# Sparse network: four of the eight turns of the kept rows move ahead of the last up product

## The diff under test

TensorE turns the first four blocks of the kept rows of tile t - 1 between the second gate product and the second up product of tile t, and the other four behind that up product; the turn of the next rows and the down product follow. ScalarE copies the first turned bank ahead of its second silu. The last tile's turns and down product keep their order.

```diff
--- before.py
+++ after.py
@@ -684,24 +684,29 @@
                             last = pe.transpose(out[:, (2 * c + i) * P:(2 * c + i + 1) * P], ahead[:, 2 * k + i, c * P:(c + 1) * P], mem.ident[:, :])
                     last.then_inc(ahead_turned.sem, 1)
 
-                def gate_up(t):
-                    pe.wait_ge(row_moved.sem, row_moved.at(t))
-                    for n in range(2):
-                        pe.wait_ge(silued.sem, silued.at(t, n - 2))
-                        pe.wait_ge(multiplied.sem, multiplied.at(t, n - 2))
-                        for out, weight in ((gate, w.wg), (up, w.wu)):
-                            for c in range(HC):
-                                last = pe.matmul(out[n][:, :], xt[:, c, :], weight[:, c, n * N2:(n + 1) * N2], start=(c == 0), stop=(c == HC - 1))
-                        last.then_inc(gated.sem, 1)
-
-                def turn_down(t):
-                    pe.wait_ge(sparse.sem, sparse.at(t))
-                    for n in range(2):
-                        pe.wait_ge(moved.sem, moved.at(t, n - 2))
-                        for k in range(4):
-                            c = 4 * n + k
-                            last = pe.transpose(turned[n][:, k * P:(k + 1) * P], kept[:, c * P:(c + 1) * P], mem.ident[:, :])
-                        last.then_inc(turn.sem, 1)
+                def gate_of(t, n):
+                    if n == 0:
+                        pe.wait_ge(row_moved.sem, row_moved.at(t))
+                    pe.wait_ge(silued.sem, silued.at(t, n - 2))
+                    for c in range(HC):
+                        pe.matmul(gate[n][:, :], xt[:, c, :], w.wg[:, c, n * N2:(n + 1) * N2], start=(c == 0), stop=(c == HC - 1))
+
+                def up_of(t, n):
+                    pe.wait_ge(multiplied.sem, multiplied.at(t, n - 2))
+                    for c in range(HC):
+                        last = pe.matmul(up[n][:, :], xt[:, c, :], w.wu[:, c, n * N2:(n + 1) * N2], start=(c == 0), stop=(c == HC - 1))
+                    last.then_inc(gated.sem, 1)
+
+                def turn_kept(t, n):
+                    if n == 0:
+                        pe.wait_ge(sparse.sem, sparse.at(t))
+                    pe.wait_ge(moved.sem, moved.at(t, n - 2))
+                    for k in range(4):
+                        c = 4 * n + k
+                        last = pe.transpose(turned[n][:, k * P:(k + 1) * P], kept[:, c * P:(c + 1) * P], mem.ident[:, :])
+                    last.then_inc(turn.sem, 1)
+
+                def go_down(t):
                     pe.wait_ge(added.sem, added.at(t, -1))
                     for n in range(2):
                         pe.wait_ge(moved.sem, moved.at(t, n))
@@ -709,19 +714,31 @@
                             last = pe.matmul(down[:, 0:H], ht[:, c, :], w.wd[:, c, :], start=(c == 0), stop=(c == I // P - 1))
                     last.then_inc(downed.sem, 1)
 
+                def gate_up(t, kept_of=None):
+                    gate_of(t, 0)
+                    up_of(t, 0)
+                    gate_of(t, 1)
+                    if kept_of is not None:
+                        turn_kept(kept_of, 0)
+                    up_of(t, 1)
+                    if kept_of is not None:
+                        turn_kept(kept_of, 1)
+
                 turn_row(0)
                 gate_up(0)
                 turn_row(1)
                 with pe.Fori(1, B - 1) as t:
-                    gate_up(t)
+                    gate_up(t, t - 1)
                     turn_row(t + 1)
-                    turn_down(t - 1)
-                gate_up(B - 1)
-                turn_down(B - 2)
+                    go_down(t - 1)
+                gate_up(B - 1, B - 2)
+                go_down(B - 2)
                 turn_ahead(0, row_t)
                 pe.wait_ge(silued.sem, silued.at(B - 1, 0))
                 turn_ahead(1, gate[0])
-                turn_down(B - 1)
+                turn_kept(B - 1, 0)
+                turn_kept(B - 1, 1)
+                go_down(B - 1)
 
             @block.scalar
             def _(act):
@@ -739,11 +756,11 @@
                         act.wait_ge(sparse.sem, sparse.at(t, -1))
                     act.activation(size[:, n * N2:(n + 1) * N2], h[:, n * N2:(n + 1) * N2], ACT.Abs).then_inc(sized.sem, 1)
 
-                def move(t):
-                    act.wait_ge(downed.sem, downed.at(t, -1))
-                    for n in range(2):
-                        act.wait_ge(turn.sem, turn.at(t, n))
-                        act.activation(ht[:, 4 * n:4 * n + 4, :].rearrange("p c s -> p (c s)"), turned[n][:, :], ACT.Copy).then_inc(moved.sem, 1)
+                def move(t, n):
+                    if n == 0:
+                        act.wait_ge(downed.sem, downed.at(t, -1))
+                    act.wait_ge(turn.sem, turn.at(t, n))
+                    act.activation(ht[:, 4 * n:4 * n + 4, :].rearrange("p c s -> p (c s)"), turned[n][:, :], ACT.Copy).then_inc(moved.sem, 1)
 
                 def norm_row(t):
                     if not isinstance(t, int) or t >= 1:
@@ -779,20 +796,23 @@
                     norm_row(t + 1)
                     silu(t, 0)
                     sizes(t, 0)
+                    move(t - 1, 0)
                     silu(t, 1)
-                    move(t - 1)
+                    move(t - 1, 1)
                     sizes(t, 1)
                     move_row(t + 1)
                 silu(B - 1, 0)
                 sizes(B - 1, 0)
+                move(B - 2, 0)
                 silu(B - 1, 1)
-                move(B - 2)
+                move(B - 2, 1)
                 sizes(B - 1, 1)
                 for t in range(GROUP):
                     norm_ahead(t)
                 move_ahead(0, row_t)
                 move_ahead(1, gate[0])
-                move(B - 1)
+                move(B - 1, 0)
+                move(B - 1, 1)
 
             @block.vector
             def _(dve):
```

## The computation

```python
h = silu(x @ w_gate) * (x @ w_up)              # 256 -> 1024
g = h.reshape(B, S, I // 4, 4)                 # of every four values
_, idx = top_k(abs(g), 2)                      # the two largest are kept
mask = (pos == idx[..., 0:1]) | (pos == idx[..., 1:2])
h_sparse = (g * mask).reshape(B, S, I)
x = x + h_sparse @ w_down                      # 1024 -> 256
```

## The kernel as it stood

| what | value |
|---|---|
| time, median of 3 runs | 2006.19 us (2001.55 to 2006.57) |
| profiled execution, its own time | 1996.45 us |
| its span | 1994.7 us |
| sparse network in the trace | about 493 to 694 us |
| TensorE busy from 560 to 660 us (100 us) | 98.00 us |
| VectorE busy in the same stretch | 75.20 us |
| ScalarE busy in the same stretch | 34.76 us |
| granted TensorE clock in the same stretch | 1.00 |

### Its profile

How to read it: one execution, slowest core, us unless ns; L and a number is a source line. 1 busy time by engine, 2 the same in 40 slices (tenths; PEclk the granted TensorE clock), 3 DMA queues, 4 the chain that set the end, 5 groups by cost and what they waited for, 6 DMA issues and landing times. The chain is left out here.

```text
span 1994.7 us, 42500 instructions
## 1 busy us (share of the span) xinstructions
PE 1789.1 (90%) x12207; PEld 1210.3 (61%) x12216; DVE 1261.6 (63%) x4137; ACT 1028.1 (52%) x2698; POOL 729.2 (37%) x707
## 2 busy tenths in 40 slices
PE   7999999998999899859899999988997788999765
PEld 4677777776565557635566666654554455887533
DVE  5666666665777635566533433456987954777697
ACT  5555555554333355311344444436888943666586
POOL 3333333332000111557355555653320011998420
PEclk9999999999999999969999999999998899999888
DMA  9990000000000000244577777650001021222100
GB/s 313 305 278 0 0 0 0 0 0 0 0 0 0 1 1 13 72 162 157 129 163 165 170 170 172 111 114 1 1 2 66 1 70 41 48 51 58 35 22 22
DMA packets 145607, 145.55 MB, mean 73 GB/s; under 512 B 49376, under 2 KB 133568, under 8 KB 145344
## 3 DMA queue, kind: packets, MB, share of 16 engines
q1 hardware_dynamic: 122432, 113.81, 19.4%
q0 software_dynamic: 23040, 30.01, 8.4%
HBM read 137.12 MB, written 66.44 MB: 102 GB/s over the span
## 5 line engine op out<-in xcount | busy, mean ns | idle before, releaser
L1711 POOL DMA_INDIRECT expert_sums<-moe_rows_in,moe_to x128 | 198.3, 1550 | 154.0 <-DMA expert_sums<-moe_rows_in,moe_to 76.5
L1977 DVE COPY moe_ht_e<-moe_turned 128x256 f32<-128x256 f32 x128 | 54.3, 424 | 204.4 <-PE moe_turned L1792 201.7
L1784 PE MATMUL moe_gate<-moe_places,moe_xt 128*128 x512 | 175.2, 465 | 3.3 <-issue 1.9
L570 ACT ACTIVATE ga_prob<-ga_score,ga_neg_max 128x128 f32<-128x128 f32 x256 | 99.6, 390 | 125.7 <-DVE ga_neg_max L443 125.7
L2067 POOL TENSOR_TENSOR ln_rstd<-ln_var,half 128x4 f32<-128x4 f32 (+1 forms) x16 | 21.6, 1349 | 365.7 <-DVE ln_var L2063 365.7
L190 POOL TENSOR_TENSOR ga_q_inv<-ga_q_sum,half 128x4 f32<-128x4 f32 x64 | 64.5, 1008 | 224.1 <-DVE ga_q_sum L426 224.1
L3327 DVE CUSTOM_DVE_ANT_0 ctxt<-wa_score,early 128x128 f32<-128x128 f32 x512 | 110.8, 287 | 47.0 <-PE wa_score L3173 46.8
L3143 POOL TENSOR_TENSOR ctxt<-ctxt,wa_top 128x512 f32<-128x512 f32 x128 | 129.9, 1042 | 17.0 <-DVE wa_top L3327 17.0
L325 PE MATMUL ga_summed<-ga_wo,ga_out_t 128*128 128x256 f32 x512 | 121.2, 380 | 0.7 <-ACT ga_out_t L578 0.7
L1784 PEld LDWEIGHTS moe_gate<-moe_places,moe_xt 128*128 128x128 f32 x512 | 90.5, 189 | 48.3 <-issue 13.2
L249 PE MATMUL ga_proj<-early,ga_xt 128*128 128x512 f32 x252 | 118.6, 593 | 0.0
(11 more groups left out here) (491 smaller groups left out, 4700.9 us busy)
## 6 DMA issues: line engine op xcount, KB each, us to landing
moe_places<-in_L_ffn_packed SPq DMA_DIRECT2D x128, 608.0 KB
slot_x<-zeros SPq DMA_DIRECT2D x24, 1076.0 KB, 13.8
moe_rows_in<-slot_x SPq DMA_DIRECT2D x128, 134.5 KB, 2.7
wa_v<-v_ctx SPq DMA_DIRECT2D x16, 180.0 KB, 3.1
early<-in_L_xattn_Wq SPq DMA_DIRECT2D x5, 512.0 KB, 7.8
x<-in_x SPq DMA_DIRECT2D x4, 512.0 KB, 9.9
ga_wo<-in_L_xattn_Wo SPq DMA_DIRECT2D x1, 2048.0 KB, 15.5
expert_sums<-zeros SPq DMA_DIRECT2D x2, 1024.0 KB, 7.8
```

What stands on the lines that cost most here:

```text
L570: last = act.activation(prob[:, n % 2, part], score[:, n % 2, part], ACT.Exp, bias=neg_max[:, n % 2, h:h + 1], accum_out=total[:, n % 2, h ...
L1711: pool.indirect_dma_start(out=mem.sums[j % SUMS], out_offset=bass.IndirectOffsetOnAxis(ap=to[:, j:j + 1], axis=0), in_=y[:, j, :], in_offs ...
L1784: last = pe.matmul(both[j % 2][:, 0:2 * FE], xt[:, j % 2, c, :], packed[:, place, c * 2 * FE:(c + 1) * 2 * FE].rearrange("p a n -> p (a n) ...
```

## On the chip

New time over old: 0.9971, so close to no change.

| | before | after |
|---|---|---|
| time, median (20 runs each) | 2005.93 us | 2000.25 us |
| lowest to highest | 1997.68 to 2014.1 us | 1993.68 to 2007.61 us |
| ratio | | 0.9971, 95% interval 0.9957 to 0.9985 |
| profiled span | 1994.7 us | 2003.2 us |
| first product of tile 2 to that of tile 15 (13 passes) | 155.08 us | 148.98 us |

The change makes the kernel 5.8 us faster (3.0 to 8.6 us by the interval). The two profiled executions stand the other way round, 8.5 us apart: each is one draw from runs that spread over 14 to 16 us, so the whole spans say nothing here and the stage itself has to be read. Behind the stage, from the first product of the next one to the end, the profiled run of after took 1310.9 us against 1300.2 (2003.2 - 692.33, 1994.7 - 694.55), which the 20 runs do not bear out.

A forecast was written before the change was run, and what follows sets the result against it. TensorE was taken to set the pace in the middle of the sparse network's loop. Middle passes, first pass and end summed as -4 + 0.5 + 0.5 = -3 us, giving 2003 us, range 1998 to 2008.

The forecast's parts named there:

- the danger that was named: Sparse network's loop: kept rows late every pass, up product, selection, turns, up product set the pace; 0.3 us longer, 2011 us.
- The likeliest outcome: Whole kernel: a change within 0.3%, given a chance of 0.84; faster by over 0.3% had 0.11, slower 0.05.
- The copies cannot start before the silu.: Middle of the loop: ScalarE's copies wait for the silu begun at 594.01; TensorE waits 0.25 us before the down product.
- 0.3 us a pass: Middle passes: of 0.4 us before the down product, some 0.1 returns at the added switch; 13 to 14 times, about 4 us.
- The slack of the kept rows: Steady loop: of 0.96 us, about 0.5 goes to the later up product, 0.3 to the shorter pass; holds narrowly.
- The first pass: First pass: kept rows come too late, TensorE waits about 1.05 us, less the 0.6 us wait for copies that goes.
- The last tile: End of the stage, where VectorE's selection is the path: the last up product comes about 0.5 us later.
- The sum: Whole kernel: -4 + 0.5 + 0.5 = -3 us, all carried to the end.

## Afterwards

### Why the prediction was right, and where a step of it missed

The prediction was 2003 us (1998 to 2008), 3 us under the 2006.19 it started from; 2000.25 us was measured, 5.8 us less than before. The direction and the mechanism held; two sizes and the account of what held the copy were off, and the danger that was named was not the one that came first. The misses partly cancel: the passes brought 2 us more than forecast, the last tile cost 0.7 us more. The likeliest outcome, a change within 0.3%, was met by little: it was 0.29%, and the interval reaches from 0.15 to 0.43%.

**The main cause.** The kernel is 5.8 us faster (ratio 0.9971, 0.9957 to 0.9985) because TensorE, which set the pace in this loop, no longer waits for ScalarE's copy of the turned rows ahead of its down product. A pass fell from 11.93 to 11.46 us, 6.1 us in the 13 passes between tile 2 and tile 15, and the 12 waits of that stretch, 5.9 us by the weight loads, are gone. Putting the turn of the next rows (0.22 us) into that gap, and nothing else, shortened a pass by 0.17 us, so the gap was waiting. Both halves of the change are needed. With TensorE's new order alone a pass took 12.20 us and the kernel was slower (ratio 1.003, 1.0008 to 1.0053); with ScalarE's new order alone a pass stayed at 11.93 us and the kernel was slower too (1.0024, 1.0004 to 1.0044). In that second kernel the kept rows came 0.9 us later and the pass did not grow, so VectorE's selection did not hold the pass before the change.

**"The copies cannot start before the silu."** This step failed. With the copy put ahead of the silu and the turns left where they were, it still began 0.64 us behind the first turn, as before: it was the turned bank that it waited for. The silu would have let it start 0.17 us earlier; it becomes the limit as soon as the turns are moved, which is why TensorE's order alone gave a wait of 0.52 us in place of 0.25. The forecast for the full change did not suffer from it, as both limits were lifted at once. The Trainium skill, "ScalarE: Activation LUTs", section "What ACT_TABLE_LOAD costs", says that activations in a row overlap by about 93 ns; the trace agrees roughly, with a 0.60 us silu and its follower 0.49 us behind the silu's start.

**0.3 us a pass.** Mis-sized: it was 0.47 us. The gap had been put at 0.4 us, with 0.1 us coming back at the added switch from turns to products. While the rows came in time that switch cost nothing: in the first passes of the changed kernel the up product starts 0.43 us behind the four turns (522.54 to 522.97), which is four times 0.11. In the later passes it is 0.48 to 0.49 us (591.29 to 591.78), as the turns' own first load then comes only with the rows. The Trainium skill, "TensorE: Matmul & The Clock Gate", section "Step-by-step: what each phase is for", has TensorE pull a weight load ahead of the products in flight; the trace agrees, with the up product's load at 591.67 and its first product at 591.78. The loads also made the gap larger than it looked: before, the down product's first load (595.31) started only together with the product (595.32), now it runs 0.11 us ahead, and from the down product to the next gate product it is 3.45 instead of 3.55 us. So 0.5 us were there to be had, and 0.47 came.

**The slack of the kept rows.** Forecast as narrow but enough; it was not quite enough. The rows end at 591.15 and are turned at 591.29, with nothing to spare. The named danger was the chain up product, selection, turns, up product. With the turns one product earlier still that chain did take over: 13.02 us a pass, 2022.96 us. Less that product of 1.72 us the chain is 11.30 us, 0.1 us below the 11.42 us of TensorE's own work. What limits the changed kernel instead is a ring that the forecast did not have: selection, first multiply, size, the copy that the change put ahead of the silu, second silu, second multiply, size, selection. It takes 11.47 us by the trace without any product of TensorE, so it sets the pace from the fourth pass on and costs 0.05 us a pass. This is read from the trace; no run took the copy out.

**The first pass.** About 0.45 us of loss were forecast (1.05 us of waiting less 0.6); 0.43 us came out, once 0.38 us of a lower clock are taken off the 13.15 us. That the sum fits is partly luck, as both terms were some 0.2 us short: without the lower clock TensorE would have waited 1.27 us for the rows (509.47 to 510.74), and what it got back from the copies was 0.74 us of waiting (from 510.19 to 511.81, less eight turns of 0.11 us) and the 0.1 us of the loads.

**The last tile.** Mis-sized: 0.5 us forecast, 1.16 measured (17.21 against 16.05 us from its first product to its own turns). The four turns ahead of its up product were counted (0.43 us), the copy ahead of its silu was not: there VectorE's statistics delay the first size, the copy comes behind it, and the second multiply follows the start of the up product by 3.45 us instead of 2.60. With TensorE's new order alone, which leaves the silu first, the tile took 16.43 us, 0.38 more than before. So the turns cost about 0.4 us, as forecast, and the copy ahead of the silu the other 0.8.

**The sum.** -6.1 + 0.4 + 1.2 = -4.5 us by the trace without the differences in the clock, against -3 forecast and -5.8 (-3.0 to -8.6) timed. Whether the last 1.3 us are noise or something outside the stage these runs cannot tell; 25 further runs of the kernel before had a median 2.1 us lower, so a difference of that size is found between two lots of runs of one kernel.

### What to carry to other kernels

When one engine sets the pace and stops once a pass for a helper's copy, split the hand-over: let the first half of the producer's work run one step earlier, so that its copy hides under the step between, and check both things that the copy needs, its data and a free engine, since moving only the one that happens to be last uncovers the other. Then compute the loop's dependency chain afresh: each step that a consumer moves forward is added to the chain, and here one step was free to within 0.05 us and the next one cost 1.6 us a pass. Work moved ahead in one engine's order can also lengthen a chain that the engine you want to relieve is not part of, as the copy ahead of the silu did. Look at first and last passes by themselves; an order that is free in the middle can lie on the path there.

### What the runs showed of the hardware

The granted clock at the edges of the stage differed between the profiled executions. The first gate product of tile 1 took 3.45 us after and 3.50 us with TensorE's order alone, and 1.79 to 1.81 us in the four other kernels. The last down product of the stage took 3.69 us with TensorE's order alone, 4.73 us before, 5.14 us after, and 5.33 to 5.63 us in the three others. There is one profile of each kernel, so how much of this belongs to the kernel and how much to the execution is not shown. ScalarE's order alone (5.51 us) from 686 to 694 us, by stretches (us, busy time and instructions of PE, PEld, DVE, ACT, POOL, granted clock, DMA share, GB/s):

```profile
686.00:694.00 8.00, 6.53 (x21) 5.36 (x22) 2.17 (x5) 1.19 (x2) 0.00 (x0) 0.57 0.00 0
```

A mean granted clock of 0.57, so for most of it TensorE ran at the lower of its two levels, 1.2 GHz. Before that product it had stood still for 4.00 us, waiting for the last kept rows; in the kernel with TensorE's order alone it had stood still for 3.13 us and ran at 1.00. But the kernel before had stood still for 3.13 us too and went down to 0.79, so the length of the wait alone does not decide it. Up to 1.9 us of difference between two traces of this stage come from that product (5.63 less 3.69), beside the 4.5 us that the change brings there.
